# Feed-forward stages of a twelve-stage network: gate rows loaded per pair, first weight split and first products moved

### What is the reference?

```python
probs = jax.nn.softmax(xt @ w_router, axis=-1)          # layer 1; 2 and 3 differ in detail
top_w, top_i = jax.lax.top_k(probs, TOP_K)
top_w = top_w / jnp.sum(top_w, axis=-1, keepdims=True)
cw = jnp.zeros((T, E), xt.dtype).at[jnp.arange(T)[:, None], top_i].add(top_w)
g = jax.nn.silu(jnp.einsum('td,edh->teh', xt, we1)) * jnp.einsum('td,edh->teh', xt, we3)
g = g * cw[:, :, None]
moe_out = jnp.einsum('teh,ehd->td', g, we2)
shared = jax.nn.silu(xt @ ws1) * (xt @ ws3) @ ws2       # layer 1 only
out = shared / (k + 1) + moe_out * (k / (k + 1))
```

### What was edited?

Where two neighbouring chunks belong to one expert (layers 2 and 3), one gate row is loaded for both instead of one for each. In the routed stages the rounding of the first weight chunk moves on ScalarE from the middle of the norm to behind the rounding of the activations, and its remainder on GpSimd waits for the activations' remainders; the constant rows of layer 1 are set by GpSimd instead of VectorE. In the first iteration of layer 1 the first two hidden units are weighed after units 1 and 2 instead of after 3; in layers 2 and 3 the first hidden units are weighed from unit 4 on, and the first two downs are issued after unit 6 instead of 5. In layer 0, one element is put through SiLU ahead of the first unit.

```diff
--- before.py
+++ after.py
@@ -326,13 +326,15 @@
                      self.gT[0:self.experts, :]).then_inc(self.stored, 16)
         sp.wait_ge(self.stored, 16)
 
+    def set_rest(self):
+        if self.rest:
+            self.nc.gpsimd.memset(self.restrow[:], self.rest_gain).then_inc(self.rest_set, 1)
+
     def round_weights(self, act):
         act.wait_ge(self.loaded, 16)
         self.nc.scalar.activation(self.w[0][:], self.wr[:], ACT.Copy).then_inc(self.rounded, 1)
 
     def split_weights(self, dve):
-        if self.rest:
-            self.nc.vector.memset(self.restrow[:], self.rest_gain).then_inc(self.rest_set, 1)
         dve.wait_ge(self.rounded, 1)
         self.nc.vector.tensor_tensor(self.w[1][:], self.wr[:], self.w[0][:].bitcast(F32), ALU.subtract).then_inc(self.split, 1)
 
@@ -420,9 +422,10 @@
     U = 2 * C
     W = 3 * D
     parts = 1 if quant else 2
-
-    downs_after = [0, 0, 0, 1, 2, 4, 5, 6] if not quant and routing[4] else [0, 0, 0, 0, 0, 2, 4, 6]
-    hidden_after = [0, 0, 0, 2, 3, 5, 6, 8] if not quant and routing[4] else [0, 0, 0, 0, 0, 4, 6, 8]
+    share = 2 if gates_per_pair == 1 else 1
+
+    downs_after = [0, 0, 0, 1, 2, 4, 5, 6] if not quant and routing[4] else [0, 0, 0, 0, 0, 0, 2, 6]
+    hidden_after = [0, 1, 2, 2, 3, 5, 6, 8] if not quant and routing[4] else [0, 0, 0, 0, 1, 3, 5, 8]
     norm = Norm(s, core, kind, norm_weight)
     wt = s.sb("weights", [P, C, W], I32 if quant else F32)
     w = [s.sb(f"weights_part{m}", [P, C, W], F32R) for m in range(parts)]
@@ -436,7 +439,7 @@
         sdn = s.sb("scales_down", [P, KD])
     else:
         router = Router(s, core, *routing)
-        gate = s.sb("gates", [P, C, T])
+        gate = s.sb("gates", [P, C // share, T])
         prod = s.sb("prod", [P, U, HALF])
     psU = s.ps("psUp", [P, 2, 2, HALF])
     psD = s.ps("psDown", [P, 4, HALF])
@@ -444,7 +447,7 @@
     psL = psD[:, 0, :].rearrange("p (t e) -> p t e", t=NT)
     psG = psD[:, 1:3, :]
     w_loaded = [s.sem(f"w_loaded{j}") for j in range(C)]
-    g_loaded = [s.sem(f"gate_loaded{j}") for j in range(C)]
+    g_loaded = [s.sem(f"gate_loaded{r}") for r in range(C // share)]
     scales_loaded, scales2_loaded = s.sem("scales_loaded"), s.sem("scales2_loaded")
     x_round, x_split, w_round, w_split = (s.sem(n) for n in ("x_rounded", "x_split", "w_rounded", "w_split"))
     up_done, silu_done, prod_done, hid_done, hid_round, hid_split, down_done = (s.sem(n) for n in (
@@ -469,21 +472,20 @@
             def load_weights(i, j):
                 sp.dma_start(wt[:, j, :], core.dram[weights][C * i + j]).then_inc(w_loaded[j], 16)
 
-            def load_gates(i, j):
-                row = C // 2 * i + j // 2 if gates_per_pair == 1 else C * i + j
-                sp.dma_start(gate[:, j, :],
-                             core.gates[bass.ds(row, 1), :].to_broadcast([P, T])).then_inc(g_loaded[j], 16)
+            def load_gates(i, r):
+                sp.dma_start(gate[:, r, :], core.gates[bass.ds(C // share * i + r, 1), :].to_broadcast(
+                    [P, T])).then_inc(g_loaded[r], 16)
 
             def open_gates():
                 router.store_rest(sp)
                 if router.rest:
-                    for j in range(C):
-                        load_gates(0, j)
+                    for r in range(C // share):
+                        load_gates(0, r)
                     router.store(sp)
                 else:
                     router.store(sp)
-                    for j in range(C):
-                        load_gates(0, j)
+                    for r in range(C // share):
+                        load_gates(0, r)
 
             def body(i, first, last):
                 for j in range(C):
@@ -498,8 +500,9 @@
                             else:
                                 router.load(sp)
                         continue
-                    sp.wait_ge(hid_done, U * i + 2 * j + 2 - U)
-                    load_gates(i, j)
+                    if not quant and j % share == share - 1:
+                        sp.wait_ge(hid_done, U * i + 2 * j + 2 - U)
+                        load_gates(i, j // share)
                 if first and quant:
                     sp.dma_start(sdn[:], core.dram["l0_scale_down"]).then_inc(scales2_loaded, 16)
                 elif first:
@@ -509,6 +512,9 @@
         @block.gpsimd
         def _(pool):
             def body(i, first, last):
+                if first and not quant:
+                    router.set_rest()
+                    pool.wait_ge(x_split, NH * KD)
                 for j in range(C):
                     if quant:
                         pool.wait_ge(w_loaded[j], 16)
@@ -599,7 +605,6 @@
             def early():
                 if not quant:
                     router.round_weights(act)
-                    round_weights(0, 0, True)
 
             def silu(i, u, first):
                 act.wait_ge(up_done, U * i + u + 1)
@@ -623,8 +628,10 @@
                     nc.scalar.activation(xr[0][:, k, cols(half)], psU[:, half, k, :], ACT.Copy,
                                          scale=norm.wcol[:, k:k + 1] if norm_weight is not None else 1.0).then_inc(x_round, 1)
             if quant:
+                nc.scalar.activation(act_s[:, 1, 0:1], core.eps[:, 0:1], ACT.Silu)
                 act.wait_ge(scales_loaded, 16)
             else:
+                round_weights(0, 0, True)
                 router.keep_logits(act, psG)
                 round_weights(0, 1, True)
                 router.exp(act)
@@ -701,12 +708,12 @@
 
             def weigh(i, u, first):
                 j, half = u // 2, u % 2
-                if half == 0:
-                    dve.wait_ge(g_loaded[j], 16 * i + 16)
+                if half == 0 and j % share == 0:
+                    dve.wait_ge(g_loaded[j // share], 16 * i + 16)
                 dve.wait_ge(prod_done, U * i + u + 1)
                 if not (first and u < 2):
                     dve.wait_ge(hid_split, U * i + u - 1)
-                nc.vector.tensor_tensor(hid[:, u % 2, :], prod[:, u, :], gate[:, j, cols(half)],
+                nc.vector.tensor_tensor(hid[:, u % 2, :], prod[:, u, :], gate[:, j // share, cols(half)],
                                         ALU.mult).then_inc(hid_done, 1)
 
             def split_hidden(i, u):
```

### Where does the old version spend its time?

One profiled execution on the slowest core, in us unless ns is written; L12 is line 12 of the kernel. 1 busy time (PEld: TensorE's weight loads), 2 busy tenths in 40 slices (PEclk: granted clock), 3 DMA queues, 4 the chain that ended last, 5 costly groups with the idle time before them and its releaser, 6 DMA issues. The chain is left out here.

```text
span 3770.1 us, 55139 instructions
## 1 busy us (share of the span) xinstructions
PE 3251.6 (86%) x16736; PEld 2534.8 (67%) x16736; DVE 2463.5 (65%) x4877; ACT 1971.1 (52%) x3957; POOL 1694.2 (45%) x1293
## 2 busy tenths in 40 slices
PE   5788698479898989988995999788889988998988
PEld 4566576148566666666883899656666666886767
DVE  4687554965577878875557565378778885555554
ACT  3787433333376767764333333277667774334333
POOL 1676221742366667752212544377666762221111
PEclk8899899889899999999998999899999999999989
DMA  2000231333201111103320000110111103332132
GB/s 76 24 31 2 77 110 61 130 103 116 62 22 28 30 30 29 27 4 122 110 80 26 1 1 1 35 33 25 26 29 32 30 7 101 109 103 93 64 98 73
DMA packets 81187, 204.07 MB, mean 54 GB/s; under 512 B 17179, under 2 KB 20379, under 8 KB 80662
## 3 DMA queue, kind: packets, MB, share of 16 engines
q1 hardware_dynamic: 80774, 200.74, 17.1%
q10 hardware_dynamic: 144, 0.07, 0.0%
HBM read 170.86 MB, written 4.69 MB: 47 GB/s over the span
## 5 line engine op out<-in xcount | busy, mean ns | idle before, releaser
L1253 POOL TENSOR_TENSOR probs<-probs,row_inverse 128x640 f32<-128x640 f32 (+7 forms) x640 | 738.9, 1159 | 485.5 <-DVE row_inverse L1279 474.3
L541 PE MATMUL psUp<-xnT_part,weights_part 128*128 128x512 f32 x3456 | 834.8, 391 | 3.3 <-DVE hidden L694 2.5
L541 PEld LDWEIGHTS psUp<-xnT_part,weights_part 128*128 128x128 f32 x3456 | 651.6, 189 | 141.6 <-POOL weights_part L515 3.3
L518 POOL TENSOR_TENSOR weights_part<-weights,weights_part 128x768 fp32r<-128x768 f32 x136 | 250.9, 1848 | 1010.9 <-ACT weights_part L597 1010.9
L1267 DVE TENSOR_REDUCE neg_max<-psS 128x1 f32<-128x640 f32 (+7 forms) x640 | 476.7, 745 | 134.4 <-PE psS L1157 133.8
L1220 ACT ACTIVATE probs<-psS,neg_max 128x640 f32<-128x640 f32 (+7 forms) x640 | 475.5, 743 | 142.5 <-DVE neg_max L1267 124.7
L1294 DVE TENSOR_TENSOR probsT_part<-psT,probsT_part 128x512 fp32r<-128x512 f32 (+1 forms) x960 | 501.9, 550 | 62.6 <-ACT probsT_part L1236 54.1
L1236 ACT ACTIVATE probsT_part<-psT 128x512 fp32r<-128x512 f32 (+1 forms) x960 | 440.7, 491 | 162.3 <-PE psT L1169 154.0
L1190 PE MATMUL psO<-probsT_part,v_parts 128*128 128x512 f32 x1440 | 441.4, 422 | 76.8 <-DVE probsT_part L1294 76.4
L1169 PE MATMUL psT<-ident,probs 128*128 128x128 f32 x2880 | 445.2, 278 | 46.5 <-DVE probsT_part L1294 44.5
L551 PE MATMUL psDown<-hidden_part,weights_part 128*128 128x512 f32 x1728 | 446.5, 395 | 32.7 <-DVE hidden_part L714 32.7
(11 more groups left out here) (315 smaller groups left out, 4842.1 us busy)
## 6 DMA issues: line engine op xcount, KB each, us to landing
gates<-gate_rows SPq DMA_DIRECT2D x136, 512.0 KB, 4.0
weights<-in_l_ffn SPq DMA_DIRECT2D x148, 384.0 KB, 4.4
qk_swapped<-qk_raw SPq DMA_DIRECT2D x384, 64.0 KB, 2.0
bc_broadcast<-bc_rows SPq DMA_DIRECT2D x32, 512.0 KB, 4.4
w_group<-in_l_wgroup SPq DMA_DIRECT2D x16, 384.0 KB, 3.2
q_whole<-q_steps SPq DMA_DIRECT2D x32, 128.0 KB
w_o_group<-in_l_wo SPq DMA_DIRECT2D x16, 256.0 KB, 2.8
rope<-in_l_rope SPq DMA_DIRECT2D x2, 1024.0 KB, 5.3
```

The source lines that it names most:

```text
L518: nc.gpsimd.tensor_tensor(w[1][:, j, :], wt[:, j, :], w[0][:, j, :].bitcast(F32), ALU.subtract).then_inc(w_split, 1)
L541: last = nc.tensor.matmul(psU[:, u % 2, g, :], wp[:, j, g * D + k * P:g * D + (k + 1) * P], xp[:, k, cols(half)], start=n == 0, stop=n == ...
L1253: self.nc.gpsimd.tensor_tensor(self.p[:, n % 4, 0:w], self.p[:, n % 4, 0:w], self.rinv[:, at:at + 1].to_broadcast([P, w]), ALU.mult).then_ ...
```

### How fast was the old version?

| | before |
|---|---|
| runs, median (lowest to highest) | 3775.6 us (3771.44 to 3776.22) |
| span of the profiled execution, first to last instruction | 3770.1 us (no other time was kept of that execution) |
| mean granted TensorE clock | 0.950 |
| PE busy | 3251.6 us (86%) |
| VectorE (DVE) busy | 2463.5 us (65%) |
| ScalarE (ACT) busy | 1971.1 us (52%) |
| GpSimd (POOL) busy | 1694.2 us (45%) |
| PE idle ahead of `down`, ended by a hidden remainder | 49.6 us in 30 waits |

### What was predicted before the run?

TensorE was taken to set the pace, idling in the eight feed-forward openings where it waits for first operands. Gains of 5, 6, 9 and 2.6 us sum to about 23 us, giving 3753 us, likely within 3740 to 3767.

### What happened to the run time?

| | before | after |
|---|---|---|
| runs, median (lowest to highest), 4 each | 3773.52 us (3767.61 to 3776.22) | 3740.23 us (3738.14 to 3743.14) |
| profiled execution: span | 3770.1 us | 3739.4 us (its own time 3741.66) |
| PE busy | 3251.6 us (86%) | 3241.7 us (87%) |
| mean granted TensorE clock | 0.950 | 0.953 |
| PE's matmuls idle ahead of `down`, ended by a hidden remainder | 32.7 us | 20.1 us |

A forecast was written before the change was run, and what follows sets the result against it.

The forecast's parts named there:

- four named gains: Routed norms 5 us, first downs of layers 2 and 3 6 us, of layer 1 9 us, layer 0 2.6 us.
- late gate rows: Layers 2 and 3: rows land after unit 4's product, 6 us per stage; with layer 1 half gained, about 3787 us.
- layer-1 openings: First down, layer 1: the 3.49 us wait disappears wholly, lowered clock in part; about 4.5 us x 2 = 9 us.
- The norm: Six routed stages: first weights' rounding moves behind the odd rows, so logits come about 0.8 us sooner; 5 us.
- Layers 2 and 3: First down: 3.49 us idle goes, about 1.9 us wait returns before down 5; net 1.5 us x 4 = 6 us.
- Layer 0: Table load of 1.28 us after the first up moves into idle time; 1.3 x 2 = 2.6 us.
- the halved gate loads: Looped iterations: they stay bound by TensorE, so halving the gate loads alone buys nothing.

### Why was the prediction right in kind and 10 us short?

The forecast was 3753 us, 22.6 below the kernel before, with 3740 to 3767 as range; measured were 3740.2, 33.3 below. Two of the four runs lie under 3740, so it is luck that the range held. All four named gains came, and the feared loss, late gate rows, did not; but a loss came that was not named, half clock behind the wait that returned in layers 2 and 3.

**The main cause: TensorE waited for its first hidden units in layer 1, and ran at half clock behind the waits.** With the first two hidden units of layer 1 weighed two units and one unit earlier and nothing else changed, the kernel took 3755.5 us against 3771.5 (ratio 0.9962, interval 0.9948 to 0.9975): 16.0 us, the largest of the three parts measured alone. Each of the two layer-1 openings became 7.0 us shorter in its trace. Half of that is the wait of 3.49 us; the other half is the clock. In the second opening six matmuls behind the wait had taken 2.65 us and the next twelve 3.50, where 1.52 and 2.88 are the durations at full speed, and the same pair was slow a second time behind a later wait of 2.04 us (2.50 and 3.68): 3.4 us over full speed in all. In that run neither pair was slow. The granted clock over the stretch from the first down to the second iteration, in the second layer-1 stage before (columns: stretch, length, busy time and count of PE, weight loads, VectorE, ScalarE and GpSimd, granted clock, DMA share, GB/s):

```profile
831.20:856.00 24.80, 22.76 (x85) 17.87 (x85) 9.03 (x15) 6.29 (x10) 1.84 (x1) 0.86 0.29 99
```

and after the whole change:

```profile
816.20:837.80 21.60, 19.56 (x86) 15.56 (x85) 10.15 (x16) 6.77 (x11) 2.21 (x2) 1.00 0.35 117
```

A mean of 0.86 against 1.00: before, part of the stretch ran at 1.2 instead of 2.4 GHz (from 832 to 834 us the granted clock is 0.50). The Trainium skill, in "TensorE: Matmul & The Clock Gate", Part 1, says that there are these two levels and that idling brings the lower one; the trace agrees as to the levels. Not every wait of this size brought the lower one: behind a wait of 3.49 us in the last layer-3 opening before, six matmuls took 1.61 us, and with only layers 2 and 3 reordered, 1.60 us behind the 3.49 us wait of this same layer-1 stage. Counted over the six profiled executions, three of which keep the 3.49 us wait in both layer-1 stages: with it the matmuls behind it were slow in five of six openings, and those behind the later 2.04 us wait in all six; without it those behind the later wait were slow in two of six. So the wait's 3.49 us are there in every opening, and the clock's share is what these executions showed, up to as much again.

**The term that was mis-sized: the layer-1 openings, and the clock with them.** The prediction gave them 4.5 us each, the wait and about 1 us of clock ("should go in part"); the rows that it read have 1.8 us of clock behind the first wait alone (2.29 and 3.88 us against 1.52 and 2.88). With the whole change the traces show 5.43 and 6.99 us. What it missed most is that the second wait's half clock could go too, although that wait stays at 2.04 us. It went in the second stage; in the first it stayed (six matmuls 2.41 us, the next twelve 3.76), which is the 1.6 us between the two.

**The norm: right mechanism, 8.0 us instead of 5.** The rounding of the first weights, 0.83 us of ScalarE, stood ahead of the rows that the transposes wait for. In the last layer-3 stage TensorE waited 0.55 us for the first odd row and then ran the other fourteen transposes without a gap; after the change all sixteen ran without one:

```profile
3613.59 3.25 PE L240 MATMUL psUp<-ident,xn 128*128 128x128 f32 x14 [0.55 <-ACT xn L220]
```

```profile
3583.44 3.75 PE L240 MATMUL psUp<-ident,xn 128*128 128x128 f32 x16 [7.63 <-DVE xn L193]
```

Moved alone, together with its remainder on GpSimd and the constant rows, it gave 11.6 us in the times (ratio 0.9975, interval 0.9963 to 0.9986). In the whole change the logits of the six stages started 0.72 to 1.05 us sooner, as forecast at 0.8; the rest is again clock, above all in the second layer-1 stage, whose twelve logit matmuls took 5.25 us before and 2.99 after (mean granted clock over that norm 0.67 and 0.86). Not all of that is the edit's: with only the order of layers 2 and 3 changed the same norm, untouched, was already 1.7 us shorter, and that of the first layer-1 stage 2.0 us longer. A second effect was not forecast: two rows on VectorE took 2.24 us while GpSimd made the first weights' remainder, and 0.73 once that ran later. The Trainium skill names such a collision in "GPSIMD Engine Reference", section 8: GpSimd shares its memory interfaces with VectorE and collides with some of its forms; the 2.24 and 0.73 us agree. This effect was not on the path: the transposes ran without a gap behind the first odd row, so the slow rows were not waited for.

**Layers 2 and 3: the wait went and returned as forecast, but the net was under half.** The forecast was that the 3.49 us wait goes, that about 1.9 us return ahead of the sixth down, since one hidden unit takes 1.98 us and shares two buffers, and that 1.5 us are left in each of four stages. Up to the second iteration it fits: 2.21 us returned, 1.19 to 1.99 were left, 6.2 in sum against 6 forecast. (Single openings scatter: in three executions that leave them as they were they took 35.27 to 37.33 us, in three with the new order 33.90 to 35.14.) What the prediction did not count is the half clock behind the new wait: the first twelve matmuls of the second iteration took 4.50 and 4.13 us in the layer-3 stages instead of 2.88 (before, the first of the two had such a stretch inside its opening, behind its 3.49 us wait: twelve matmuls in 4.56 us; the second had none). That and the same in layer 2 cost 3.55 us, so 2.6 of the 6.2 us remain.

That 2.21 is close to 1.9 is partly luck, for another chain held the sixth down. The fifth unit did wait for an earlier down, as forecast. But from the fifth unit's remainder to the sixth's, 3.87 us passed and not 1.98: in program order the sixth weighing stands behind the product of the eighth unit, this behind its SiLU, and this behind ScalarE's rounding of the next weights (0.83 us at 3619.43 in the last layer-3 opening). The weighing itself (3621.39) took 1.34 us instead of 0.68, while GpSimd made the remainder of those weights; it did so in all twelve such openings of the three executions with the new order. The order alone gave 10.9 us in the times; in its trace 7.0 in the openings less 1.3 behind them, and the rest lies where nothing was changed.

**Layer 0: right.** The table load of 1.28 us left the path; 1.5 us in each stage against 1.3 forecast; in the executions that leave layer 0 alone the first down came 15.4 to 16.3 us behind the norm's start, with the load moved 14.3 to 15.1. The Trainium skill gives 1283 ns for a load in "ScalarE: Activation LUTs", section "What ACT_TABLE_LOAD costs", and the trace agrees.

**The strongest way to the other side, late gate rows, did not occur.** Even with four loads the first weighing began straight behind the product, 6.9 us after the loads' issue (3617.73 to 3624.65). And loading a row per chunk again in the whole change gave 3743.7 us, not to be told from 3740.2 by these few runs: the halved gate loads are worth nothing measurable, as forecast.

The parts do not add up: 16.0, 11.6 and 10.9 us alone and 3.0 us of layer 0 make 41.5, and the whole gave 33.3. The medians of the kernel before differ by 2 us between the two sets of runs, the intervals are 7 to 11 us wide, the half clock behind the new wait of layers 2 and 3 cost 1.3 us with the order alone and 3.55 with everything, and the same half-clock stretch is won by two edits or lost again by a third (the first layer-1 opening: 33.42 us with the weighing alone, 35.01 and, with a gate row per chunk, 35.06 with everything). How the rest divides stays open. So does the fall of 2.7 us in the attention ahead of the second layer-2 feed-forward, which the diff doesn't touch; it was there in some of the runs and not in others.

### What carries over to other kernels?

When an in-order engine stands idle at the head of a pipeline, look how many units of other work lie between a producer's last input and its first consumer: here one line of an issue order, two entries moved by one or two units, gave 16 us of 3771. Price a removed TensorE wait by the wait and by the matmuls behind it: if they are slow in the trace, that slowness may go too, as it did here (3.49 us of wait, 7.0 us saved). And price an order that moves a wait by the buffers and the program order that will stop it next: the 3.49 us in layers 2 and 3 came back as 2.21. Count such a gain beyond the new wait: up to the second iteration layers 2 and 3 gained 6.2 us, and the slow matmuls right behind took 3.55 of them back.

### What did the runs show of the hardware that was not expected?

The clock behind equal waits differed: six matmuls behind a wait of 2.04 us at the same place of the same stage took 2.50 us in the kernel before, 2.84 with the norm moved, and 1.66 with the first hidden units weighed earlier. A wait's length alone does not tell in these rows whether the clock falls.

The clock differed between executions in stages of the same code. With only layers 2 and 3 reordered, the second layer-1 stage, which runs before layer 2 and has the code of before, took 191.96 us instead of 195.31, and the norm of the first one 15.38 us instead of 13.36; whether the edit had a part in that is not shown. Differences of 3 us in one stage between single profiled executions are therefore no proof of a local cause. The looped iterations behind the openings repeat far better: where their opening kept its order they took 101.91 to 101.93 us in layer 3.

VectorE's elementwise work on two memory operands also slows beside GpSimd: one weighing took 1.34 us instead of 0.68 in the last layer-3 opening after the change, while GpSimd made a remainder of weights. Of the 272 weighings of that execution, the 12 that overlapped such a remainder by more than 0.3 us took 0.92 to 2.05 us, each 0.55 us longer than the overlap; the other 260 took 0.68 to 0.70.
